# Spare slots of a mixture scattered to rows of their own, and the second sum gathered in scratch and copied to the output

### What does this kernel compute?

```python
S, E, K, F = 4096, 8, 2, 512
C = int(math.ceil(K * S / E * 1.25))            # 1280 slots per expert
top_vals, top_idx = jax.lax.top_k(softmax(xf @ Wg), K)
keep = loc < C                                   # loc: place of the token in its expert
gates = top_vals * keep
gates = gates / jnp.maximum(gates.sum(-1, keepdims=True), 1e-09)
...
hid = gelu(inp @ W_in[..., :F]) * (inp @ W_in[..., F:])
out_e = jnp.einsum('ecf,efh->ech', hid, W_out)
y = (gathered * gates[..., None]).sum(axis=1)
```

### What was edited?

The collecting tensor `sums` gets 1280 further rows. A spare slot is no longer sent over the bound but to row 4096 + its place within the expert; the bound becomes 4096 + 1280 - 1 and a row over it would be an error. The further rows are cleared once, at the start, by two stores of a zeroed tile of 640 KB each. Both mixtures collect in `sums`, and after the second one's last scatter has landed, one DMA copies its first 4096 rows to `out`.

```diff
+def clear_aside(c, sp, sum_dram):
+
+    sp.wait_ge(c["blank_ready"], 1)
+    for q in range(2):
+        sp.dma_start(sum_dram[TOK + q * CAP // 2:TOK + (q + 1) * CAP // 2, :].rearrange("(p j) c -> p (j c)", p=P), c["blank"][:]).then_inc(c["zeroed"], 16)
...
 def build_constants(kit, c, pool, link):
 
     nc = kit.nc
+    nc.gpsimd.memset(c["blank"][:], 0.0).then_inc(c["blank_ready"], 1)
...
+    link(nc.gpsimd.iota(c["aside_i"][:].rearrange("p (e j) -> p e j", e=EXP), pattern=[[0, EXP], [P, ST]], base=TOK, channel_multiplier=1))
+    link(nc.gpsimd.tensor_copy(c["aside"][:], c["aside_i"][:]))
     pool.sem_inc(c["made"], 1)
...
-            sp.dma_start(sum_dram.rearrange("(t p) d -> p t d", p=P), x[:].rearrange("p (t d) -> p t d", d=D)).then_inc(sums_out, 16)
+            if r == 0:
+                clear_aside(c, nc.sync, sum_dram)
+            sp.dma_start(sum_dram[0:TOK, :].rearrange("(t p) d -> p t d", p=P), x[:].rearrange("p (t d) -> p t d", d=D)).then_inc(sums_out, 16)
             sp.wait_ge(gates_ready, TOPK)
             sp.dma_start(xn_dram.rearrange("(t p) d -> p t d", p=P)[:, :, D:], gates[:]).then_inc(gates_out, 16)
+            sp.wait_ge(c["zeroed"], 2 * 16)
             sp.wait_ge(sums_out, 16)
...
+            if out_dram is not None:
+                sp.wait_ge(added, EXP * ST * 16)
+                sp.dma_start(out_dram.rearrange("(p r) d -> p (r d)", p=P), sum_dram[0:TOK, :].rearrange("(p r) d -> p (r d)", p=P)).then_inc(copied, 16)
+                sp.wait_ge(copied, 16)
...
-            last_row = nc.gpsimd.to_reg(TOK - 1)
+            last_row = nc.gpsimd.to_reg(TOK + CAP - 1)
...
                     nc.gpsimd.indirect_dma_start(sum_dram, bass.IndirectOffsetOnAxis(ap=sum_row[:, at:at + 1], axis=0), res[j][:], None,
-                                                 bounds_check=last_row, oob_is_err=False, compute_op=ALU.add).then_inc(added, 16)
+                                                 bounds_check=last_row, oob_is_err=True, compute_op=ALU.add).then_inc(added, 16)
...
+                    pool.wait_ge(c["zeroed"], 2 * 16)
                     pool.wait_ge(held["sums_out"], 16)
...
-                link(nc.vector.tensor_scalar(none[:], numbers[:], 0.0, float(TOK), ALU.is_equal, ALU.mult))
+                link(nc.vector.scalar_tensor_tensor(none[:], numbers[:], 0.0, c["aside"][:], ALU.is_equal, ALU.mult))
...
-        sum_dram = scratch("sums", (TOK, D))
+        sum_dram = scratch("sums", (TOK + CAP, D))
...
-        def mixture(r, to_dram, tail=None):
+        def mixture(r, out_dram, tail=None):
...
-                routing = route(kit, c, r, x, w["Wg"], w["W_in"], w["W_out"], xn_dram, to_dram, held, tail)
-                mixing = experts(kit, c, r, w["W_in"], w["W_out"], xn_dram, to_dram, held)
+                routing = route(kit, c, r, x, w["Wg"], w["W_in"], w["W_out"], xn_dram, sum_dram, held, tail)
+                mixing = experts(kit, c, r, w["W_in"], w["W_out"], xn_dram, sum_dram, held, out_dram)
...
-            mixture(0, sum_dram)
+            mixture(0, None)
...
         mixture(1, out, tail)
```

More of the change, by code:

```diff
@@ L123, in constants @@
         "lane": kit.sb("lane", [P, 1]),
+        "aside": kit.sb("aside", [P, SLOTS]),
         "before_tile": kit.sb("before_tile", [NK, NK]),
@@ L823, in route, with experts @@
         return {"sync": sync, "gpsimd": gpsimd, "vector": vector, "scalar": scalar, "tensor": tensor}
-def experts(kit, c, r, w_in_dram, w_out_dram, xn_dram, sum_dram, held):
+def experts(kit, c, r, w_in_dram, w_out_dram, xn_dram, sum_dram, held, out_dram):
     nc = kit.nc
@@ L850, in experts @@
         (w_loaded, w_split, w_rest, s_tposed, s_hi_done, s_lo_done, a_done, g_done, gelu_done, hid_done,
-         h_hi_done, h_lo_done, o_done, res_ready, res_free, gate_parts, gate_ready) = kit.sems_again(
+         h_hi_done, h_lo_done, o_done, res_ready, res_free, gate_parts, gate_ready, copied) = kit.sems_again(
             "experts", "w_loaded w_split w_rest s_tposed s_hi_done s_lo_done a_done g_done gelu_done hid_done "
-            "h_hi_done h_lo_done o_done res_ready res_free gate_parts gate_ready")
+            "h_hi_done h_lo_done o_done res_ready res_free gate_parts gate_ready copied")
         added = kit.sem(f"e{r}_added")
@@ L2214, in program @@
         with ExitStack() as first:
-            for name, width in (("rank_i", EXP), ("spots_i", P), ("lane_i", 1)):
+            c["blank"] = kit.sb("blank", [P, ST // 2 * D], F32, first)
+            for name, width in (("rank_i", EXP), ("spots_i", P), ("lane_i", 1), ("aside_i", SLOTS)):
                 c[name] = kit.sb(name, [P, width], I32, first)
             c["x_in"] = kit.sems("const_x_in", "0 1 2 3")
-            c["wg_in"], c["made"] = kit.sems("const", "wg_in made")
-            mixture(0, sum_dram)
+            c["wg_in"], c["made"], c["blank_ready"], c["zeroed"] = kit.sems("const", "wg_in made blank_ready zeroed")
+            mixture(0, None)
         with ExitStack() as passing:
```

### What did one profiled run look like?

The page is one execution under the profiler, slowest core; times in us unless marked ns, Lnnn a source line. Parts: engine busy times, 40 slices in busy tenths (PEclk is TensorE's granted clock), DMA queues, the critical chain, the costliest instruction groups (busy, mean ns, idle before and its releaser), DMA issues. The chain is left out here.

```text
span 1641.9 us, 25414 instructions
## 1 busy us (share of the span) xinstructions
PE 1448.2 (88%) x8838; PEld 1088.4 (66%) x8840; DVE 1021.8 (62%) x2599; ACT 710.9 (43%) x1116; POOL 692.0 (42%) x650
## 2 busy tenths in 40 slices
PE   4599999999735799999999999999874999999996
PEld 3488888899634455555555555555554888888986
DVE  7656555555365677777777778875374565565553
ACT  5233333333122146666565566665462333333331
POOL 1525555664332443333333332224305256556643
PEclk9799999999967689999999999999986999999998
DMA  9434434442267926666666579552174244344422
GB/s 308 141 63 92 72 79 91 97 92 32 27 199 214 264 96 175 162 168 175 167 164 163 149 182 255 169 164 92 42 243 109 58 93 77 71 94 97 96 28 24
DMA packets 125191, 208.60 MB, mean 127 GB/s; under 512 B 24280, under 2 KB 86232, under 8 KB 122008
## 3 DMA queue, kind: packets, MB, share of 16 engines
q1 hardware_dynamic: 88456, 160.06, 34.0%
q0 software_dynamic: 30720, 38.46, 14.5%
q10 hardware_dynamic: 5904, 8.66, 1.8%
HBM read 126.36 MB, written 84.64 MB: 129 GB/s over the span
## 5 line engine op out<-in xcount | busy, mean ns | idle before, releaser
L2005 ACT ACTIVATE a_wts<-a_s_psum 128x1024 f32<-128x1024 f32 (+1 forms) x384 | 300.8, 809 | 183.4 <-PE a_s_psum L2122 181.2
L1881 DVE CUSTOM_DVE_ANT_0 a_m_psum<-a_m_psum,mask 128x128 f32<-128x128 f32 (+3 forms) x512 | 249.0, 502 | 131.4 <-PE a_m_psum L2097 123.6
L2097 PE MATMUL a_m_psum<-a_kp,a_qp 96*128 96x512 f32 (+2 forms) x768 | 289.1, 411 | 25.2 <-DVE a_parts L1881 9.8
L2097 PEld LDWEIGHTS a_m_psum<-a_kp,a_qp 96*128 96x128 f32 x768 | 149.4, 197 | 144.8 <-DVE a_parts L1881 61.5
L1031 ACT ACTIVATE e_act_a<-e_a_psum 128x512 f32<-128x512 f32 (+1 forms) x192 | 100.3, 527 | 292.6 <-PE e_a_psum L1108 263.7
L948 DVE TENSOR_TENSOR e_hid<-e_act_a,e_g_psum 128x512 f32<-128x512 f32 (+1 forms) x192 | 114.6, 597 | 175.1 <-PE e_g_psum L1108 136.2
L1829 POOL TENSOR_SCALAR_AFFINE_SELECT a_wts<-a_wts 128x512 f32<-128x512 f32 x128 | 78.2, 634 | 334.6 <-ACT a_wts L2005 334.6
L2122 PE MATMUL a_s_psum<-a_qp,a_kp 97*128 97x512 f32 (+2 forms) x768 | 210.3, 356 | 0.4 <-ACT a_wts L2005 0.2
L890 POOL DMA_INDIRECT out<-e_res,e_sum_row x80 | 136.2, 1702 | 151.0 <-ACT e_res L1043 136.3
L890 POOL DMA_INDIRECT sums<-e_res,e_sum_row x80 | 129.4, 1618 | 153.1 <-ACT e_res L1043 139.7
L243 POOL DMA_INDIRECT e_slots<-normalized,e_token x160 | 164.0, 1025 | 65.4 <-issue 47.8
(11 more groups left out here) (268 smaller groups left out, 2695.6 us busy)
## 6 DMA issues: line engine op xcount, KB each, us to landing
packs<-x_res SPq DMA_DIRECT2D x48, 512.0 KB, 5.9
e_w_raw<-in_W_in SPq DMA_DIRECT2D x16, 1024.0 KB, 8.4
a_qp<-packs SPq DMA_DIRECT2D x16, 1024.0 KB, 8.0
a_kp<-packs SPq DMA_DIRECT2D x16, 1024.0 KB, 14.0
e_w_raw<-in_W_out SPq DMA_DIRECT2D x16, 512.0 KB, 8.4
normalized<-r_xn SPq DMA_DIRECT2D x16, 512.0 KB, 4.4
x_res<-sums SPq DMA_DIRECT2D x8, 1024.0 KB, 11.3
packs<-q_pack SPq DMA_DIRECT2D x16, 512.0 KB, 6.3
```

What stands on the lines that cost most here:

```text
L1881: nc.vector.tensor_tensor_reduce(products, products, c["mask"][:, QC - width:], 1.0, MASKED, ALU.add, ALU.max, top).then_inc(max_read, 1)
L2005: nc.scalar.activation(wts[(u * NS + s) % 2][:, j, 0:w], s_ps[q % 2][:, 0:w], ACT.Exp).then_inc(weighed, 1)
L2097: nc.tensor.matmul(m_ps[bank((n, h, z))][:, 0:stream], qp[n % NB][0:PACK, h, qt * P:(qt + 1) * P], kp[n % NB][0:PACK, h, part * QC:part * ...
```

### How long did it take before?

| | us |
|---|---|
| median of 3 executions | 1647.91 (1643.63 to 1648.06) |
| the profiled execution's own time | 1643.63 |
| span of its profile | 1641.9 |
| TensorE busy | 1448.2 (88%) |
| VectorE busy | 1021.8 (62%) |
| ScalarE busy | 710.9 (43%) |
| GpSimd busy | 692.0 (42%) |
| HBM read / written | 126.36 MB / 84.64 MB |

### Did it help?

The edit cost 0.72% of the run time.

| | before | changed |
|---|---|---|
| median of 14 executions each, us | 1645.07 (1635.04 to 1651.14) | 1657.12 (1649.62 to 1664.46) |
| ratio, 95% interval | | 1.0072 (1.0052 to 1.0090) |
| span of the profile, us | 1641.9 | 1640.0 |
| HBM read / written, MB | 126.36 / 84.64 | 130.56 / 90.14 |

The changed kernel is slower by 0.72%, that is 0.0072 x 1645.07 = 11.8 us (8.6 to 14.8), half of the 22 us that were forecast.

A forecast was written before the change was run, and what follows sets the result against it. TensorE was taken to bound the second mixture until 1626.5 us, then a chain of scatter waits and the landing. Copy 19 + SyncE 1 + clearing 1 + landing 1 = 22 us, so 1647.9 becomes 1670 us, range 1660 to 1682.

The forecast's parts named there:

- The direction and the main cost: Kernel end: slower, chance 0.95, mainly by a 4096 KB DRAM-to-DRAM copy behind the last landing that nothing overlaps.
- the last 7.5 us: Kernel end: about 7.5 us after the last scatter issue taken as its rows landing at 1641.9 us, the copy following.
- The copy's own time: Kernel end: copying 4096 KB within DRAM, reading and writing the same memory, estimated at 16 to 25 us, likeliest 19.
- SyncE's wait and the end: Kernel end, around the closing copy: 1 us added for SyncE's wait and the end.
- The last landing: Kernel end: spare rows, skipped before, are now added, raising DMA traffic; may lengthen the last landing by 1 us.
- The clearing stores: Kernel start: 1.31 MB of zeros, 5.2 us, delay the gates' store, 4 us early before; about 1 us comes through.
- The rival: 160 scatters each 0.6 us cheaper, last landing shorter, copy 8 us: 1646 us; chance faster 0.02, within 0.3% 0.03.

### Why was the prediction wrong?

**The direction and the main cost were right.** The prediction was that the kernel gets slower by a copy of 4096 KB placed behind the last scatter's landing, with nothing to overlap it. It got slower, by 11.8 us (8.6 to 14.8), and the copy is the main cause: added alone to the kernel before, it made it 12.9 us slower (7.5 to 18.1), and cut to 128 KB in the changed kernel it left 3.6 us (-1.8 to 9.0).

**The step that failed is the reading of the last 7.5 us.** The prediction took the time from the end of the last scatter's issue to the end of the program, 7.5 us, for the landing of its rows, and put the copy behind all of it. The rows had landed 2.76 us after the issue began, 1.2 us after it ended. The other 6.33 us were GpSimd's closing, with a DMA share of 0.00: an instruction named DRAIN, which the trace records but no view counts as busy, takes 5.94 us of them. SyncE issues the copy when the rows have landed, and GpSimd drains meanwhile. So the copy replaces 6.33 us instead of adding to them: landing to end went from 6.33 us to 15.19 us with the copy alone, which is 8.9 us for a copy that lands in 14.8. Two runs show that it is the drain: a copy of 128 KB, 2.4 us long, left the 6.33 us as they were, and with GpSimd held until the full copy had landed, the drain ran behind it and the time from the last scatter's issue to the end grew from 19 to 25.2 us. (The median was then 5.9 us above that of the changed kernel with its clearing stores moved back, which ran beside it; with four executions each that alone is not clear of the noise.)

The Trainium skill, "Perfetto Trace Analysis", section "DMA Instruction — SWDGE (GPSIMD)", says that the profiler's end of such an instruction is when the descriptors (the orders to the DMA engines) have been generated, not when the data has moved. The trace agrees: the issue is recorded as 1.55 us, and the semaphore was full 1.2 us (spare rows skipped) or 2.1 to 2.2 us (all 128 rows added) after that end. The page would have warned that a landing lies behind the row, but the landing was the smaller part of what lay there.

**The copy's own time was put too high.** Its likeliest time was put at 19 us, on the argument that a copy within DRAM reads and writes the same memory, and a store does not. It landed in 14.8 to 15.1 us in five traces, about as the store of the same 4096 KB from SBUF (15.4 and 16.2 us). Those two figures, known beforehand, were the better guess. SyncE's wait and the end took 0.37 us and not 1 us.

**The last landing was right.** It was expected 1 us longer because spare rows are now added: 3.66 to 3.76 us against 2.76 us, with the DMA share of that stretch up from 0.05 to 0.62. What was missed is that it comes twice. The first mixture ends with a block of its own: from the start of its last result on ScalarE to the start of GpSimd's drain it was 6.27 us with spare rows skipped (two traces) and 7.20 to 7.36 us with them added (five traces).

**The clearing stores were not worth 1 us at the start.** They were to delay the gates' store and by it the first gather. The gates' store of the first mixture landed 5.8 us after its issue in the changed kernel, against 4.4 us before (two further traces with the clearing ahead: 5.7 and 5.9 us; a third: 4.5 us). It was still 2.8 us ahead of the first gather, which is held by VectorE's token list and started at its old distance from the gates. (The 5.2 us reckoned for the zeros is 5.1 us by the same rows, which changes nothing.) The first result of expert 0 did come 4 to 6 us later in four of the five traces with spare rows (102.5 to 103.9 us, against 98.3 us). With the clearing moved behind the gates' store it was as late (103.8 us), and in the fifth trace, with the clearing ahead, it came at 98.1 us. So the clearing is not what sets it; what does stays open.

**The rival did not happen.** The strongest way to end not slower was that scatters become 0.6 us cheaper without the lenient bounds check. They did not: the last ones took 1.55 us before and after, and the mean of all 160 went from 1.66 to 1.68 us.

The sum by what the traces show: 8.9 us for the copy net of the drain, 1.0 us for the landing at the end, 1.0 us for the landing in the first mixture, 10.9 us together, against a measured 11.8 us (8.6 to 14.8). The forecast of 22 us was 6.3 us too high by the closing of GpSimd that the copy hides, about 4 us by the copy's size, 0.6 us by SyncE's wait and the end and 1 us by the clearing; it was 1 us too low by the first mixture's landing. The range began 3 us above the measured 1657.12 us, and 2.8 us of that are not the change's: the forecast was added to 1647.9 us, and the kernel before has a median of 1645.07 us in 14 executions.

The sum leaves out the later first result in the first mixture. In the traces of the result it was 4.3 us late at the first result and 0.6 us at that mixture's last (440.2 against 439.6 us), so most of it was made up on the way there; among the three kernels traced later on one chip, the two with spare rows reached that point 5.4 and 7.3 us later (440.6 and 442.5 us) than the one with the copy alone (435.2 us). How much of this is the change's and how much differs between executions, the runs do not resolve, and the measured interval leaves room for up to 4 us of it.

### What carries over to other kernels?

Before something is put behind "the last landing", split the tail: take the time at which the semaphore is full, the time of the last transfer, and what lies between them and the end. Where the last stretch shows no busy engine and a DMA share of 0.00, look for closing work of one engine. Here it was GpSimd's drain, and work of another engine that needed only the landing ran beside it: a copy of 2.4 us cost nothing in the tail, one of 15 us cost 8.9 us. Where a row at hand moves the same number of bytes, take the term from that row until something shows otherwise, and a single trace whose time lies far from the median should be read by stretches.

### What did the runs show of the hardware that was not expected?

GpSimd's drain at the end of a block with indirect DMAs took 5.94 to 5.95 us in both mixtures of all seven traces, and 5.94 us also when its last scatter had landed 15 us earlier, so its length does not hang on how long ago the transfers landed; in the changed kernel it also ended 9 us before the copy had landed. In the two blocks between the mixtures GpSimd's drain took 2.4 and 0.71 us, and in the opening one 0.17 us. What sets its length was not tried.

A copy of 4096 KB within DRAM ran at 4.19 MB / 15.0 us = 280 GB/s, no slower than the store of the same bytes from SBUF (15.4 and 16.2 us), though the copy had the DMA engines to itself and the stores did not: 5.0 to 5.2 MB in all moved in the 16 us after a store's issue.
